# A macaron block: where the v projection stands in the even steps

### Which function is being tuned?

```python
def _layer(x, wqkv, qs, ksc, wo, lg, lb, w1, b1, w2, b2):
    h = shift_token(x)                      # half of the columns come from the row before
    q, k, v = jnp.split(h @ wqkv, 3, axis=-1)
    ...                                     # 8 heads of 64
    q = l2norm(q) * qs
    k = l2norm(k) * ksc
    q, k = rotary_xpos(q, k)
    o = local_attention(q, k, v)            # windows of 128, each with the one before
    x = x + o @ wo
    h = shift_token(x)
    mu = h.mean(-1, keepdims=True)
    var = h.var(-1, keepdims=True)
    h = (h - mu) / jnp.sqrt(var + 1e-05) * lg + lb
    a, g = jnp.split(h @ w1 + b1, 2, axis=-1)      # 682 columns each
    h = a * jax.nn.gelu(g, approximate=False)
    return x + h @ w2 + b2
```

### What does the change do?

In even steps (j of 0 or 2) TensorE issues the v projection right behind the attention product, ahead of the first two hidden chunks, and ScalarE copies v ahead of the first two gelus. Odd steps keep their order. No instruction is added or removed.

```diff
@@ TensorE, step @@
                 spread_rinv()
                 if j % 2 == 0:
                     weigh()
+                    project(x, 2, S_BANK[3][:], "v_proj")
                 if ffn:
                     if j == 0:
                         pe.wait_ge(S["rest_ready"], START + 3 * (2 * b + ((i - 1) >> 3)) + 2)
...
                     hidden_chunk(f, c0 + 1)
                 if j % 2:
                     weigh()
-                project(x, 2, S_BANK[3][:], "v_proj")
+                    project(x, 2, S_BANK[3][:], "v_proj")
                 transpose_qk(x, 1)
                 transpose_qk(x, 0)
@@ ScalarE, step @@
                 nc.scalar.activation(rinv[:], ACC, ACT.Copy).then_inc(S["rinvT_sb"], 1)
+                if j % 2 == 0:
+                    v_out(x, (j + 1) % QW)
                 if ffn:
                     gelu(f, c0)
                     gelu(f, c0 + 1)
                     gg_high(f, c0)
-                v_out(x, (j + 1) % QW)
+                if j % 2:
+                    v_out(x, (j + 1) % QW)
                 if ffn:
                     gg_high(f, c0 + 1)
                 qT_out(x)
```

### What does the profiler show before the change?

How to read it: one execution, slowest core, us unless ns; L and a number is a source line. 1 busy time by engine, 2 the same in 40 slices (tenths; PEclk the granted TensorE clock), 3 DMA queues, 4 the chain that set the end, 5 groups by cost and what they waited for, 6 DMA issues and landing times.

```text
span 3533.2 us, 75290 instructions
## 1 busy us (share of the span) xinstructions
PE 3049.7 (86%) x22822; PEld 2603.8 (74%) x22822; DVE 2590.7 (73%) x7725; ACT 2247.2 (64%) x5315; POOL 1932.9 (55%) x1954
## 2 busy tenths in 40 slices
PE   0899999988999999577877775999999999999997
PEld 0788888877888888545555553788888888888887
DVE  4777777776777777388888886777777777777774
ACT  1677777777777777322222223788787777878784
POOL 1556655655566555344454443556566555666664
PEclk9999999999999999778888887999999999999998
DMA  6111111111111111100000003011111111111111
GB/s 199 44 34 39 33 33 33 34 33 33 33 34 36 40 33 33 60 8 19 25 31 19 19 19 122 25 33 36 39 36 33 33 33 33 42 37 36 35 33 42
DMA packets 177055, 138.94 MB, mean 39 GB/s; under 512 B 27411, under 2 KB 173606, under 8 KB 176934
## 3 DMA queue, kind: packets, MB, share of 16 engines
q1 hardware_dynamic: 170544, 136.95, 12.3%
q10 hardware_dynamic: 6390, 0.81, 0.2%
HBM read 83.17 MB, written 46.14 MB: 37 GB/s over the span
## 4 chain that ended last, share of the span: by engine, by line
PE 63%; DVE 14%; ACT 9%; issue 8%; POOL 3%; DMA 1%; SPq 1%; DVEq 0%; POOLq 0%; ACTq 0%; PEldq 0%
PE QK L468 12%; PE SC L468 11%; PE TP L468 10%; PE VB L468 4%; PE OB L468 4%; PE OB L619 4%; PE SC L587 3%; PE SC L595 3%; PE TP L587 3%; PE TP L595 2%; DVE hT_lo L1165 2%; ACT probs L914 2%; ACT pT L921 2%; ACT hT_hi L882 2%; PE VB L488 2%
## 5 line engine op out<-in xcount | busy, mean ns | idle before, releaser
L914 ACT ACTIVATE probs<-probs,neg_maxima 128x256 f32<-128x256 f32 x1024 | 506.8, 497 | 69.5 <-DVE neg_maxima L1197 68.2
L1634 POOL TENSOR_TENSOR gg_lo<-gf,gg_hi 128x256 fp32r<-128x256 f32 x320 | 235.9, 737 | 379.5 <-ACT gg_hi L901 379.5
L468 PE MATMUL SC<-hT_hi,w_hi 128*128 128x256 f32 x1024 | 301.1, 294 | 86.7 <-DVE hT_lo L1165 86.7
L1172 DVE SCALAR_TENSOR_TENSOR gf<-SC,small,gl 128x256 f32<-128x256 f32 x256 | 117.7, 478 | 236.5 <-ACT gl L894 236.5
L468 PE MATMUL SC<-hT_lo,w_hi 128*128 128x256 f32 x1024 | 290.2, 283 | 0.0
L468 PE MATMUL SC<-hT_hi,w_lo 128*128 128x256 f32 x1024 | 289.9, 283 | 0.0
L619 PE MATMUL OB<-pT,V 128*64 128x128 f32 x4096 | 254.1, 277 | 26.0 <-ACT pT L921 26.0
L468 PEld LDWEIGHTS SC<-hT_hi,w_hi 128*128 128x128 f32 x1024 | 196.9, 192 | 100.3 <-issue 86.0
L1600 POOL TENSOR_TENSOR inv_norm<-sq_sums_clipped,halfpow 128x8 f32<-128x8 f32 x130 | 213.8, 1644 | 92.2 <-DVE sq_sums_clipped L1130 89.4
L619 PEld LDWEIGHTS OB<-pT,V 128*64 128x64 f32 x4096 | 223.2, 138 | 50.3 <-ACT pT L921 42.3
L894 ACT ACTIVATE gl<-SC,small 128x256 f32<-128x256 f32 x256 | 121.7, 475 | 179.9 <-PE SC L468 179.2
(11 more groups left out here) (268 smaller groups left out, 11288.8 us busy)
## 6 DMA issues: line engine op xcount, KB each, us to landing
u_in<-u_dram SPq DMA_DIRECT2D x136, 128.0 KB, 2.1
u_dram<-x SPq DMA_DIRECT2D x64, 256.0 KB, 2.1
u_shift<-u_dram SPq DMA_DIRECT2D x136, 64.0 KB, 2.3
rope_raw<-in_rope SPq DMA_DIRECT2D x136, 64.0 KB, 2.2
xres<-in_x SPq DMA_DIRECT2D x32, 256.0 KB, 2.7
mid<-xres SPq DMA_DIRECT2D x32, 256.0 KB, 2.1
xres<-mid SPq DMA_DIRECT2D x32, 256.0 KB, 2.6
out<-xres SPq DMA_DIRECT2D x32, 256.0 KB, 2.1
```

What stands on the lines that cost most here:

```text
L468: ins = nc.tensor.matmul(out, left[a], right[c], start=(first and n == 0), stop=(last and n == 2))
L914: ins = nc.scalar.activation(probs[:, hp, hh, :], probs[:, hp, hh, :], ACT.Exp, bias=neg_maxima[:, h:h + 1], scale=-1.0, accum_out=rowsum[ ...
L1634: G.tensor_tensor(gg[1][:, c, :], gf[:, c % 2, :], gg[0][:, c, :].bitcast(F32), ALU.subtract).then_inc(S["gg_ready"], 1)
```

### How fast was the old version?

| what | value |
|---|---|
| median of 3 runs | 3531.84 us |
| profiled execution | 3535.07 us |
| its span | 3533.2 us |
| TensorE busy (PE) | 3049.7 us, 86% |
| VectorE busy (DVE) | 2590.7 us, 73% |
| ScalarE busy (ACT) | 2247.2 us, 64% |
| GpSimd busy (POOL) | 1932.9 us, 55% |
| chain that ended last, by engine | PE 63%, DVE 14%, ACT 9%, issue 8%, POOL 3% |
| busy TensorE, 200 to 1600 us (first stack) | 1242.74 of 1400 us, granted clock 0.95 |
| busy TensorE, 1600 to 1950 us (state space) | 278.24 of 350 us, granted clock 0.84 |
| busy TensorE, 2300 to 3450 us (second stack) | 1096.48 of 1150 us, granted clock 0.99 |

### Faster or slower?

Faster: a run takes 1.3% less time than it did.

The changed kernel took 3487.13 us (median of 4 executions, 3471.7 to 3499.94) against 3530.03 us before (4 executions, 3528.21 to 3545.98). The ratio is 0.9868, 95% interval 0.9821 to 0.9916, so it is faster by 1.3%. The profiled execution took 3496.14 us, with a span of 3494.1 us.

A forecast was written before the change was run, and what follows sets the result against it. The prediction took TensorE to set the pace in the window steps of the two stacks. Filling its hole was to save 1.0 us in each of 60 even steps: 3531.8 - 60 = 3472 us, range 3450 to 3506 us.

The forecast's parts named there:

- The hole takes the v projection almost exactly, 1.40 us each: Even steps, TensorE's wait before the first feed-forward chunk: 86.7 us in 62 times; v projection of 1.39 us fits it.
- some tenths later: Even steps whose hole is shorter than the v projection: the feed-forward chunks start some tenths of a us later.
- The input transposes move up by about 0.9 us: End of even steps: next input transposes wait for the copy of k, ending at 1069.25, and move from 1070.19, about 0.9 us.
- 1.0 us a step, 60 steps, 60 us: Whole gain: 1.0 us per even step, over 15 trips, two even steps, two stacks, 60 us.
- The first gelu slips, the second takes it up: ScalarE, even steps: v copy (0.60 us) and table load (1.28 us) delay the first gelu some tenths; the second absorbs it.
- The slower case: Even steps: gelu slip goes on through gates, k copy and exponentials, 0.4 us in each of 60, 3556 us; slower: chance 0.05.

### Why was the prediction right?

The main cause of the 43 us (1.3%) gained is that work was put into a hole of TensorE, as forecast. In even steps TensorE waited for VectorE's low part of the hidden tile. The v projection, 1.39 us of work with no such need, now stands in the wait: 73.6 of its 86.7 us are gone. In what follows a stack's length is that from its first to its last reciprocal of the row sums, an operation that occurs once in each step. With the move on TensorE alone, ScalarE's order left as it was, the two stacks took 1287.5 and 1239.3 us against 1285.8 and 1240.8 us in the changed kernel and 1313.5 and 1261.7 us before. TensorE's reordering is thus the whole effect on the stacks.

- **The hole takes the v projection almost exactly, 1.40 us each.** True for the step with j = 2 (1.42 or 1.43 us in all 30 of them), which was the step it was read from. The mean of 1.40 us over all 62 waits is not that of the steps. Four of the waits, 3.3 to 3.4 us each, stand behind the last step of a stack, which the change does not touch; they make up 12.9 of the 13.1 us that are left after the change. Without them it is 73.4 us in 58 waits, 1.27 us each, and those with j = 0 have a median of 1.33 us in the first stack (1.04 us in another profile of the same kernel) and 0.68 us in the second. In the second stack TensorE's timeline of the kernel before has this line ahead of the first chunk, j = 0:

```profile
2592.46 0.36 PE L468 MATMUL SC<-hT_hi,w_hi 128*128 128x256 f32 x1 [0.68 <-DVE hT_lo L1165]
```

  A hole of 0.68 us cannot hide 1.39 us, so the chunks start later there. The prediction allowed for that ("some tenths later") but took nothing off for it.
- **The input transposes move up by about 0.9 us.** The reciprocal of the row sums in the step with j = 2, before and after:

```profile
1056.10 0.20 DVE L1228 RECIPROCAL rinv_row<-rowsum 128x8 f32<-128x8 f32 x1 [0.84 <-ACT probs L914]
...
1033.50 0.20 DVE L1232 RECIPROCAL rinv_row<-rowsum 128x8 f32<-128x8 f32 x1 [0.83 <-ACT probs L915]
```

  Counted from it, the input transposes (1070.19 us before, 1046.67 after) stood at 14.09 us and now stand at 13.17: 0.92 us. The reason given was also the right one: the copy of k stays where VectorE's queue lets it start, and TensorE's wait for it grew from 4.3 to 19.8 us. With the copy put ahead of the attention output's normalisation the stacks lost another 20.6 us.
- **1.0 us a step, 60 steps, 60 us.** This term was mis-sized. The two profiles of each kernel give 27.7 us in the first stack and 20.9 us in the second, 48.6 us in all, or 0.81 us a step. With only the steps of j = 2 moved, that step went from 21.78 to 20.84 us in the trip read; it is worth the 1.0 us. The steps with j = 0 fell short: on average they gained 0.85 us in the first stack, which itself varies by some 5 us, and 0.45 us in the second, where their hole was shortest.
- **The first gelu slips, the second takes it up.** Right for the stacks: it made no difference to their length whether ScalarE's v copy and the table load of 1.28 us stood ahead of the first gelu or not. In the step with j = 2, counted from the reciprocal, the first gelu went from 9.23 to 9.66 us and the second only from 10.71 to 10.75 us. The Trainium skill, "ScalarE: Activation LUTs", section "What ACT_TABLE_LOAD costs", states about 1283 ns for the load, which agrees with the 1.28 us here.
- **The slower case: the first gelu's slip goes on to the exponentials, 0.4 us in each step.** It did not occur: both kinds of even step became shorter on average in both stacks.

The predicted 3472 us lay 15 us below the median of 3487.13. About 11 us of that is the mis-sized term. Most of the rest comes from a part that the prediction did not look at: the state-space part between the stacks has two lengths, near 605 and 631 us, in kernels with the same code there (from the first to the last transpose of its output). All seven profiles of whole kernels are near one or the other. The executions of the kernel before stand in two groups 20 us apart (24 and 12 of 36), those of the changed kernel in two groups 24 us apart (4 and 4 of 8). That the groups of times are the two lengths is inferred, since only two executions of each of these kernels were profiled. Group against group the change brings 3527.1 - 3478.0 = 49.1 us and 3547.6 - 3501.8 = 45.8 us, which is close to the 48.6 us that the stacks lost. The medians differ by 43 us, because three of the four executions of before in the comparison, but two of the four of the changed kernel, were of the lower group. Whether the change alters how often the longer length comes is open: 4 of 8 against 12 of 36 is too little to tell.

That TensorE did not fill the hole itself also agrees with the Trainium skill: "TensorE: Matmul & The Clock Gate", section "Step-by-step: what each phase is for", says that matmuls stay in program order and only weight loads are pulled ahead. In the trace of before, the v product, with its operands long there, stood behind the waiting chunk.

### What carries over to other kernels?

An in-order engine that waits for a chain on other engines is best given work that is already free to run. Moving that work is worth at most the shorter of itself and the hole: here 1.0 us came of 1.39 us of work in a hole of 1.43 us, and 0.34 us in a hole of 0.68 us. Read the hole in each kind of step, since a mean over all waits can hide one of half the size, and can hold waits that are no part of the steps. Then look for what was waiting behind it: here the copy that released the next step had to move too, and it took another 20.6 us off the stacks (16 and 20 us between groups of executions).

Before a difference of 1% is put down to an edit, compare the length of the parts that were not edited.

### What did the hardware show that was not expected?

The state-space loop runs at two speeds, although its code is the same in all these kernels. In the view by windows, at a stretch of one trip of it, a second profile of the kernel before (columns: stretch, its us, then busy us and count of PE, PEld, DVE, ACT, POOL, then the granted clock, DMA share and GB/s):

```profile
1615.00:1693.50 78.50, 61.88 (x281) 41.95 (x280) 66.61 (x191) 18.63 (x53) 37.66 (x31) 0.85 0.07 22
```

and a second profile of the changed kernel:

```profile
1600.00:1682.00 82.00, 62.34 (x280) 42.74 (x280) 66.48 (x191) 18.83 (x52) 38.37 (x32) 0.85 0.07 21
```

The same work takes 78.5 or about 82 us at the same mean granted clock of 0.85, a mix of the levels of 2.4 and 1.2 GHz. What differs is where in the trip TensorE stands. The transposes of the state-space output in one trip, in the same profile of the kernel before:

```profile
1619.58 0.63 PE L727 MATMUL TP<-ident,qk 128*128 128x128 f32 x4 [2.24 <-DVE qk L1437]
...
1641.04 0.63 PE L727 MATMUL TP<-ident,qk 128*128 128x128 f32 x4 [2.25 <-DVE qk L1437]
```

and of the changed kernel:

```profile
1600.90 1.09 PE L728 MATMUL TP<-ident,qk 128*128 128x128 f32 x4 [2.77 <-DVE qk L1441]
...
1623.35 1.09 PE L728 MATMUL TP<-ident,qk 128*128 128x128 f32 x4 [7.27 <-DVE qk L1441]
```

Four transposes take 1.09 us there, not 0.63. The granted clock was 0.50 over them, the level of 1.2 GHz, and 1.00 over those of the kernel before. A wait of 7.27 us takes the place of one of 2.25 us. In both profiles of the changed kernel all eight trips are slow: the wait is 6.0 us in the first trip and 7.3 us in the other seven. In the first profile of the kernel before only the seventh of the eight trips is slow:

```profile
2039.11 1.09 PE L727 MATMUL TP<-ident,qk 128*128 128x128 f32 x4 [7.29 <-DVE qk L1437]
```

That trip took 81.5 us and those around it 78.5 to 78.7 us, which is most of the difference between 606.9 us in this profile and 603.4 us in the other. So the slow pattern can last for one trip or for all eight. A loop of waits that keeps its low-clock stretches at the same places from trip to trip would look like this, but no run here shows that the clock is the cause and not a consequence. Alone, the part never took the longer length in five executions. What starts the slow pattern was not settled.
